# Attention: the chain that prepares queries and keys moved one chunk earlier in each step

## The edit

Every helper of the chain from the rotation to the second part goes one chunk earlier, on all the engines that have a share in it. VectorE: scale_heads from chunk 1 to 0, rotate from 8 to 7, head_totals from 11 to 10, centre from 12 to 11, variance from 14 to 13. TensorE: z_to_T from 3 to 2. ScalarE: the copy of the transposed result from 3 to 2, the first part from 4 to 3, the second part from 6 to 5, the square from 13 to 12, the logarithm and exponential of the variance from 15 to 14. GpSimd's and SyncE's programs stay as they are.

```diff
@@ TensorE
-                    if prepare and c == 3:
+                    if prepare and c == 2:
                         z_to_T(i + 2)
@@ ScalarE
-                    if prepare and c == 3:
+                    if prepare and c == 2:
                         b = i + 2
                         wait(act, z_psum, b + 1)
                         act.activation(zT[:, :], bank[B_Z], ACT.Identity, scale=head_w[:, :], bias=head_b[:, :]
...
-                    if prepare and c == 4:
+                    if prepare and c == 3:
                         b = i + 2
                         wait(act, zT_ready, b + 1)
...
-                    if prepare and c == 6:
+                    if prepare and c == 5:
                         wait(act, rest_ready, i + 3)
...
-                    if project_ and c == 13:
+                    if project_ and c == 12:
                         wait(act, centred_ready, i + 4)
                         wait(act, rope_ready, i + 4)
                         act.activation(square[:, :, :], centred[:, :, :], ACT.Square).then_inc(square_ready, 1)
-                    if project_ and c == 15:
+                    if project_ and c == 14:
                         wait(act, spread_ready, i + 4)
                         act.activation(newton[:, :, :], spread[:, :, :], ACT.Ln).then_inc(ln_done, 1)
@@ VectorE
-                    if prepare and c == 1:
+                    if prepare and c == 0:
                         scale_heads(i + 2)
...
-                    if project_ and c == 8:
+                    if project_ and c == 7:
                         rotate(i + 3, 1 - u)
                     if maxima_ and c == 9:
                         negated1(i + 1, 0)
+                    if project_ and c == 10:
+                        head_totals(i + 3)
                     if project_ and c == 11:
-                        head_totals(i + 3)
-                    if project_ and c == 12:
                         centre(i + 3)
-                    if project_ and c == 14:
+                    if project_ and c == 13:
                         variance(i + 3)
```

## The computation

```python
q = (_ln(x, qn_w, qn_b) @ q_w + q_b).reshape(b, c, HEAD, HD).transpose(0, 2, 1, 3)
q = _rotary(q, x, rh_w, rh_b)
k = _rotary(k, x, rh_w, rh_b)
qn = _ln(q, ln_w, ln_b)
kn = _ln(k, ln_w, ln_b)
scores = jnp.einsum('bhqd,bhkd->bhqk', qn, kn) / np.sqrt(HD).astype(np.float32)
attn = jax.nn.softmax(scores, axis=-1)
a = jnp.einsum('bhqk,bhkd->bhqd', attn, v)
a = a.transpose(0, 2, 1, 3).reshape(b, c, dims)
return a @ out_w + out_b
```

## Where the time went without the edit

| | before |
|---|---|
| median of 3 executions | 3154.28 us |
| profiled execution | 3153.83 us |
| its span | 3152.0 us |
| granted TensorE clock, mean of the span | 0.849 |
| attention's first and last score matmul (L817) | 364.6 and 1072.1 us |
| exponentials (L957), 512 | 288.5 us busy |
| maxima reductions (L1164), 512 | 345.6 us busy |
| score matmuls (L817), 1024 | 194.6 us busy, 69.9 us idle ahead of them |

### One profiled run, no edit

How to read it: one execution, slowest core, us unless ns; L and a number is a source line. 1 busy time by engine, 2 the same in 40 slices (tenths; PEclk the granted TensorE clock), 3 DMA queues, 4 the chain that set the end, 5 groups by cost and what they waited for, 6 DMA issues and landing times. The chain is left out here.

```text
span 3152.0 us, 55215 instructions
## 1 busy us (share of the span) xinstructions
PE 2160.3 (69%) x14052; PEld 1479.2 (47%) x14053; DVE 1970.0 (63%) x5649; ACT 1112.5 (35%) x2153; POOL 1522.7 (48%) x1687
## 2 busy tenths in 40 slices
PE   3184588888888637744999992058885379999900
PEld 1173244444444315543888882023333358888700
DVE  7764588888888486586232654368888933336632
ACT  3121366666666432221444441011111134444400
POOL 0010333333333100137777777746662677777674
PEclk9597699999999868955999996579997589999955
DMA  2900232232323100022565652100002145656523
GB/s 66 320 0 4 62 76 70 72 72 70 75 67 78 33 1 1 1 106 82 165 171 165 170 164 78 50 4 0 0 0 84 41 130 166 170 158 171 148 53 85
DMA packets 336803, 269.88 MB, mean 86 GB/s; under 512 B 42380, under 2 KB 310354, under 8 KB 336210
## 3 DMA queue, kind: packets, MB, share of 16 engines
q1 hardware_dynamic: 202578, 151.46, 17.1%
q0 software_dynamic: 32768, 67.17, 7.1%
q10 hardware_dynamic: 101376, 50.34, 6.6%
HBM read 141.22 MB, written 125.83 MB: 85 GB/s over the span
## 5 line engine op out<-in xcount | busy, mean ns | idle before, releaser
L1164 DVE TENSOR_REDUCE att_maxima<-all_psum 128x2 f32<-128x512 f32 x512 | 345.6, 686 | 134.9 <-PE all_psum L828 120.4
L1344 POOL DMA_INDIRECT slots_x<-moe_b_x_scaled,moe_b_pos x256 | 255.2, 997 | 139.4 <-issue 77.7
L1344 POOL DMA_INDIRECT slots_x<-moe_a_x_scaled,moe_a_pos x256 | 255.3, 997 | 127.2 <-issue 77.8
L957 ACT ACTIVATE att_exps<-all_psum 128x512 f32<-128x512 f32 x512 | 288.5, 584 | 42.2 <-PE all_psum L817 41.4
L1355 POOL DMA_INDIRECT moe_b_gathered<-slots_y,moe_b_pos x256 | 247.4, 966 | 86.8 <-issue 78.9
L1355 POOL DMA_INDIRECT moe_a_gathered<-slots_y,moe_a_pos x256 | 247.9, 969 | 83.9 <-issue 80.6
L817 PE MATMUL all_psum<-att_q_stack,att_k_stack 128*128 128x256 bf16 x1024 | 194.6, 278 | 69.9 <-ACT att_exps L957 36.6
L828 PE MATMUL all_psum<-att_k_stack,att_q_stack 128*128 128x256 bf16 x1024 | 200.7, 279 | 31.0 <-DMA att_q_stack<-zeros 10.7
L1681 DVE TENSOR_SCALAR moe_a_lin<-all_psum 128x512 f32<-128x512 f32 x96 | 66.4, 691 | 248.1 <-ACT moe_a_act_glu L1519 247.7
L1681 DVE TENSOR_SCALAR moe_b_lin<-all_psum 128x512 f32<-128x512 f32 x96 | 66.4, 691 | 247.0 <-ACT moe_b_act_glu L1519 246.6
L1429 PE MATMUL all_psum<-moe_a_w,moe_a_slot_x_T 128*128 x768 | 185.2, 385 | 0.0
(11 more groups left out here) (498 smaller groups left out, 5303.3 us busy)
## 6 DMA issues: line engine op xcount, KB each, us to landing
slots_x<-zeros SPq DMA_DIRECT2D x48, 512.0 KB, 6.9
moe_a_slot_x<-slots_x SPq DMA_DIRECT2D x96, 256.0 KB
slots_y<-moe_a_slot_y ACTq DMA_DIRECT2D x96, 256.0 KB
moe_b_slot_x<-slots_x SPq DMA_DIRECT2D x96, 256.0 KB
slots_y<-moe_b_slot_y ACTq DMA_DIRECT2D x96, 256.0 KB
att_k_stack<-att_parts SPq DMA_DIRECT2D x192, 96.0 KB
att_parts<-att_qk_parts SPq DMA_DIRECT2D x64, 192.0 KB, 2.2
att_q_stack<-att_parts SPq DMA_DIRECT2D x128, 64.0 KB
```

What stands on the lines that cost most here:

```text
L957: act.activation(probs[:, c % RING, :], bank[B_ATT[c % 2]], ACT.Exp, scale=float(1.0 / np.sqrt(DH))).then_inc(exp_ready, 1)
L1164: dve.tensor_reduce(maxima[:, qt, CH * pair:CH * (pair + 1)], bank[B_MAX[c % 2]].rearrange("p (h k) -> p h k", h=CH), AXX, ALU.max).then_i ...
L1344: pool.indirect_dma_start(out=slots_x, out_offset=bass.IndirectOffsetOnAxis(ap=pos[:, t, k:k + 1], axis=0), in_=xs_all[:, t, :], in_offset ...
```

## Measured

Run time went up by 0.85%.

The change makes the kernel slower: 3180.97 us median of 4 executions (3179.93 to 3183.34), against 3154.94 us for the kernel before on the same chip; the ratio is 1.0085, with a 95% interval of 1.0069 to 1.0101. The span of the profiled execution is 3178.9 us, the mean granted clock of TensorE 0.837 instead of 0.849.

The account below looks back on a forecast made before the run. A ring of in-order waits, no full engine, was taken to bound each step. +0.8 +0.7 -0.3, about 1.2 us in some 31 steps, made 37 us, cut to about 30 for an earlier square: 3184 us, range 3140 to 3215.

Parts of the forecast that it names:

- the logarithm ahead of exponential 15: ScalarE, chunk 14: its wait for the variance delays the last product and chunk 0 about 1.6 us; 0.8 us returns; +0.8 us.
- the transposes in chunk 2: TensorE waits there for the normed heads, after VectorE's first reduction; chunk 3 comes 0.7 us later than today at like start.
- the earlier store: Parts are ready about a chunk sooner, but the store's second half waits for TensorE's eighth chunk; gain at most 0.3 us.
- a ring of in-order waits: Each step: TensorE waits for exponentials, ScalarE in order for VectorE, next chunk 0 for the maxima's rows; no engine is full.
- The strongest way to the other side: Variance a whole chunk sooner, exponential 15 hardly waits, exponential 0 starts sooner: 0.7 us gained a step, 3132 us; faster 0.27.

## Review

### Why the prediction was right, and where its steps missed

The main cause of the measured outcome has two parts: TensorE's transposes of the normed heads now stand ahead of work that used to run while VectorE made those heads, and a piece of idle time in each step lets TensorE's clock fall. A step here is one sequence of the pipeline, 22.69 us before and 23.83 us after. "At full clock" means with unused matmuls put into TensorE's long gaps, which brought its granted clock to 1.00. The front half of the change is the scaling of the heads, the transposes, their copy and the two parts; the back half is what runs from the rotation to the logarithm.

- At full clock the change costs 0.63 us a step. In chunk 2 the transposes stand ahead of chunk 3's scores, a maxima chunk and a product with the values, which used to run while VectorE scaled the heads. From the first output matmul (L896, chunk 13) to the transposes (L869) takes 9.61 us before and 9.00 us with the change at full clock, only one maxima reduction (0.69 us) less on VectorE. From the transposes to the next output matmul takes 13.08 us before and 14.31 us then: TensorE's idle time there is 0.85 us in both, and its busy time goes from 12.23 to 13.46 us. With the front half of the change alone and TensorE's gaps filled the numbers are the same, 8.97 and 14.31 us.
- The other 0.51 us a step is TensorE's clock. Behind a wait of 1.94 us for exponential 15, which stands behind the logarithm, the granted clock is 0.50 for about 3 us of each step. With seven unused matmuls put into that gap the clock over the steps was 1.00 instead of 0.92, and the kernel took 3170.6 instead of 3181.0 us.

Over 28 steps the two make 32 us, and the filling of the pipeline, 7.3 us shorter, makes that 25.

The forecast was 3184 us, in a range of 3140 to 3215; measured were 3181 us. Its sum was +0.8 us a step for the logarithm ahead of exponential 15, +0.7 for the transposes in chunk 2, and -0.3 for the earlier store, in about 31 steps. Point by point:

- That each step is bound by a ring of in-order waits was right. That the logarithm at chunk 14 would hold exponential 15, and delay the last product and chunk 0 by 1.6 us, of which about half comes back at exponential 0, is about what the trace shows: chunk 0 starts 6.0 us after the first output matmul instead of 4.4, exponential 0 6.7 us instead of 5.7.
- Counting that delay as a cost was the step that failed. With only the logarithm put behind exponential 15 again the kernel took 3207.7 us, 27 us more. The delay is not on the path to the transposes, since VectorE's program sets them: its first maxima reduction of a step starts 7.3 us after the output matmul in the kernel before, with the logarithm put back and with the change at full clock alike (7.5 us with the change as made, where chunk 0 comes late and at half clock). Taken away at the last product, the wait returns ahead of the transposes, 2.44 us a step, and there the half clock falls on the stretch in which TensorE is busiest: 15.91 us instead of 14.58 for the same matmuls. At full clock the term is about zero: the whole change and its front half alone both take 23.3 us a step.
- The term of the transposes, +0.7 us, was right in size: 0.6 us a step at full clock. The reason was half right. VectorE sets when the heads are ready, but the first reduction doesn't wait for TensorE's transposes of the maxima, as the row was read; it stands behind the residual's statistics in VectorE's own program, and in the step of the kernel after that is shown it starts at 689.77, ahead of those transposes (L908, 690.76).
- The granted clock was left out, a term put at nothing. It was 0.99 in the steady steps before and 0.92 after, and costs 0.51 us a step in the change as made. With the front half alone, where TensorE idles 2.04 and 1.83 us with little work between, it costs 1.34 us of a step of 24.6: filling both gaps brought 3198.1 us down to 3169.8.
- The gain of at most 0.3 us a step from the earlier store was wrong in size and in worth. The rows of the maxima are issued 2.0 us sooner against the output matmul, and TensorE's wait for them (0.79 us a step before) has gone; with the front half alone chunk 0 starts 3.6 us after the output matmul instead of 4.4. But the transposes wait for VectorE, so nothing of it reaches the step. No run tested the store by itself.
- The shorter filling of the pipeline, 7.3 us in all, was not foreseen. It comes with the front half: with that alone the steady steps began 5.8 us sooner than before, with the back half alone 1.0 us later.

So two misses were of like size and opposite sign: a term of 0.8 us a step that isn't on the path, and the clock's 0.5 us, which was left out. That 3184 us lies within 3 us of the measured time is in part luck. The Trainium skill, in "TensorE: Matmul & The Clock Gate", section "What's actually happening", says that the throttled clock is the default and activity releases it, with two levels, 1.2 and 2.4 GHz; the rows agree on the levels (0.50 and 1.00).

The strongest way to the other side, that the earlier rotation would bring the variance forward by a whole chunk, didn't come: the variance starts 0.6 us sooner after the output matmul (2.41 instead of 3.01 us), a reduction less ahead of it, and ScalarE waits for it 1.93 us a step instead of 1.78.

What stays open is the back half's own cost. Alone it costs 0.63 us a step (3175.1 us), and 0.59 with the logarithm left in place (3171.4 us). The rotation's collision with GpSimd (1.40 us for a product that takes 0.42 us alone) and TensorE's waits for late reductions (1.40 us a step) are both seen in the latter's trace, and were not tried one by one. Undoing either half alone therefore doesn't give the kernel before back.

### What to carry to other kernels

In a pipeline of in-order programs a helper is worth moving earlier only if what it consumes really comes earlier. Count the producer's instructions that the move skips (here one reduction, 0.69 us) against the consumer's work that now stands behind the wait (here 1.23 us). Judge where a wait of TensorE falls, not only how long it is: a step with 3.1 us of idle time was longer than one with 3.6 us had been, in part because two microseconds of it stood in one piece and the clock fell behind it. And a delay that looks costly in the timeline may only be slack of another chain; putting it back is a cheap test, and it can make the kernel slower.

### What the runs showed of the hardware

- A gap of 1.94 us in each step of some 24 us, between stretches in which TensorE is nearly fully busy, was enough for a granted clock of 0.50 in about 3 us of every step. Matmuls whose results nobody reads, put in the gap, kept it at 1.00, and made the kernel 10 us faster (3170.6 instead of 3181.0 us); with the front half of the change alone and two such gaps they made it 28 us faster (3169.8 instead of 3198.1 us).
- In the two kernels with only the back half moved, a VectorE product of two tiles in SBUF (128x256) took 1.40 us instead of 0.42, as it started just behind a GpSimd product (128x512, 1.18 us): it lasted until that had ended. The Trainium skill, in "SBUF — State Buffer", section "SBUF: two separate sides", says that such a VectorE operation and a GpSimd one share a port pair as an exclusive lock, held for the whole instruction; the rows agree: 1.31 us for the product started at 698.71, against an end of GpSimd's at 699.74. VectorE's scaling of the inputs (L1085) shows something like it in the kernel after, 0.95 us in the mean instead of 0.50, beside GpSimd's subtraction (L777): one of 1.68 us started at 694.63, 0.45 us ahead of the subtraction, and ended at 696.31, just behind its end (696.23). Whether that has the same cause was not tested; TensorE's matmuls show no wait for VectorE's reductions there.
